# Third-layer scores: one 128-column product in place of two 64-column products side by side

**Trace summary.** How to read it: one execution, slowest core, us unless ns; L and a number is a source line. 1 busy time by engine, 2 the same in 40 slices (tenths; PEclk the granted TensorE clock), 3 DMA queues, 4 the chain that set the end, 5 groups by cost and what they waited for, 6 DMA issues and landing times.

```text
span 307.5 us, 4100 instructions; the slowest of 8 cores (304.8 to 307.5 us)
## 1 busy us (share of the span) xinstructions
PE 296.8 (97%) x1455; PEld 182.9 (59%) x1455; DVE 208.6 (68%) x339; ACT 138.4 (45%) x262; POOL 12.1 (4%) x17
## 2 busy tenths in 40 slices
PE   8799999999999999999989999999999999999996
PEld 6344544466665445644567656656654778667885
DVE  4216523899987764457888876956249988775874
ACT  3340321454423442465745667522366545527531
POOL 1000100001111001000000000000000000000022
PEclk9799999999999999999999999999999999999999
DMA  6999999999999999998765876004999765000000
GB/s 141 354 317 282 356 314 340 320 334 329 268 336 330 316 283 311 286 277 284 258 247 194 270 247 240 11 2 139 321 307 310 296 215 198 0 2 1 0 2 34
DMA packets 11824, 69.75 MB, mean 227 GB/s; under 512 B 1446, under 2 KB 2470, under 8 KB 3996
## 3 DMA queue, kind: packets, MB, share of 16 engines
q1 hardware_dynamic: 11648, 69.34, 69.2%
q10 hardware_dynamic: 156, 0.14, 0.2%
HBM read 69.22 MB, written 0.26 MB: 226 GB/s over the span
## 4 chain that ended last, share of the span: by engine, by line
PE 68%; DVE 16%; issue 7%; ACT 4%; DMA 3%; SPq 0%; DVEq 0%; ACTq 0%
PE bank L1224 31%; PE bank L1149 6%; PE bank L1155 6%; PE bank L1162 5%; DVE w_low L758 5%; PE o_banks L1471 4%; PE bank L1307 4%; DMA w_ring<-in_w 3%; PE bank L1178 2%; PE bank L1456 2%; PE bank L1446 2%; DVE small L1024 2%; PE bank L1481 2%; ACT w_high L450 1%; DVE small L1036 1%
## 5 line engine op out<-in xcount | busy, mean ns | idle before, releaser
L758 DVE TENSOR_TENSOR w_low<-w_ring,w_high 128x2048 fp32r<-128x2048 f32 x28 | 63.9, 2287 | 8.8 <-ACT w_high L450 8.5
L450 ACT ACTIVATE w_high<-w_ring 128x1024 fp32r<-128x1024 f32 x56 | 55.6, 1048 | 0.0
L1224 PE MATMUL bank<-w_ring,l_rows 128*128 128x512 f32 x112 | 51.9, 600 | 0.7 <-ACT l_rows L500 0.7
L1224 PE MATMUL bank<-w_ring,oT 128*128 128x512 f32 x112 | 52.2, 600 | 0.1
L1224 PEld LDWEIGHTS bank<-w_ring,l_rows 128*128 128x128 f32 x112 | 20.0, 190 | 21.4 <-issue 21.1
L1224 PEld LDWEIGHTS bank<-w_ring,oT 128*128 128x128 f32 x112 | 19.8, 190 | 19.5 <-issue 18.3
L504 ACT ACTIVATE qT<-bank 128x512 f32<-128x512 f32 x25 | 14.8, 593 | 32.3 <-PE bank L1307 32.3
L550 ACT ACTIVATE s_sb<-s_sb 128x256 f32<-128x256 f32 (+1 forms) x24 | 11.7, 489 | 32.2 <-DVE s_sb L1025 32.1
L1224 PE MATMUL bank<-w_ring,cT 128*128 128x512 f32 x48 | 22.4, 593 | 0.0
L1307 PEld LDWEIGHTS bank<-identity,rows 128*128 128x128 f32 x128 | 15.6, 140 | 11.3 <-issue 6.9
L466 ACT ACTIVATE small<-small 128x1 f32<-128x1 f32 (+1 forms) x21 | 6.2, 295 | 31.3 <-DVE small L772 22.5
(11 more groups left out here) (184 smaller groups left out, 414.2 us busy)
## 6 DMA issues: line engine op xcount, KB each, us to landing
w_ring<-in_w SPq DMA_DIRECT2D x61, 1024.0 KB, 10.5
w_ring<-in_w SPq DMA_DIRECT2D x2, 512.0 KB, 8.7
packed<-in_packed SPq DMA_DIRECT2D x1, 512.0 KB, 24.1
bias_F<-in_biasF SPq DMA_DIRECT2D x2, 256.0 KB, 16.8
up_F<-in_upF SPq DMA_DIRECT2D x2, 256.0 KB, 7.7
gate_w<-in_gF SPq DMA_DIRECT2D x1, 504.0 KB, 19.3
up_F<-in_upF SPq DMA_DIRECT2D x1, 448.0 KB, 24.7
x<-in_x SPq DMA_DIRECT2D x1, 256.0 KB, 3.5
```

The source lines that it names most:

```text
L450: nc.scalar.activation(high_area(n)[:, half], ring[n % RING][:, half], ACT.Copy).then_inc(w_hi, 1)
L758: nc.vector.tensor_tensor(low_area(n), ring[n % RING][:, :], high_area(n).bitcast(F32), ALU.subtract).then_inc(w_lo, 1)
L1224: ins = nc.tensor.matmul(dst, lhs(c), w[:, c, :], start=first and c == 0, stop=last and c == KC - 1)
```

**Starting point.**

| what | value |
|---|---|
| median of three runs | 309.32 us (308.02 to 309.65) |
| the profiled execution: own time, span of its slowest core | 309.35 us, 307.5 us |
| spans of the cores | 304.8 to 307.5 us |
| busy: PE, PEld (weight loads, overlap PE) | 296.8 us (97%), 182.9 us (59%) |
| busy: DVE, ACT | 208.6 us (68%), 138.4 us (45%) |
| chain that ended last | PE 68%, DVE 16%, issue 7%, ACT 4%, DMA 3% |
| granted TensorE clock of the slowest core | 0.994 |

**Task.**

```python
def _L3_xattn_ref(latents, context, Wq, Wk, Wv, Wo):
    ...
    hidden_states = jnp.concatenate([context, latents], axis=1)
    q = (latents @ Wq).reshape(b, q_len, N_KV_HEADS, N_GROUPS, HEAD_DIM)
    k = (hidden_states @ Wk).reshape(b, kv_len, N_KV_HEADS, HEAD_DIM)
    v = (hidden_states @ Wv).reshape(b, kv_len, N_KV_HEADS, HEAD_DIM)
    scale = 1.0 / math.sqrt(HEAD_DIM)
    scores = jnp.einsum('bqhgd,bkhd->bhgqk', q, k) * scale
    attn = jax.nn.softmax(scores.astype(jnp.float32), axis=-1).astype(q.dtype)
    out = jnp.einsum('bhgqk,bkhd->bqhgd', attn, v)
    out = out.reshape(b, q_len, N_HEADS * HEAD_DIM)
    return out @ Wo
...
x = x + _L3_xattn_ref(_layernorm(x, axis=-1), ctx_4096, L3_xattn_Wq, L3_xattn_Wk, L3_xattn_Wv, L3_xattn_Wo)
```

**Modification.** In the third layer, each quarter of a group's scores is one product with 128 stationary columns (64 queries of two heads of a batch, which lie side by side in `q`) that fills all 128 rows of the bank. The columns, the moving keys, the bank and the semaphores stay the same. A group has 4 products in place of 8, the layer 32 in place of 64. The scores of the first two layers (L1456) stay as they are.

```diff
                             for j in range(4):
                                 at = (g // 2) * 2 * P + (j // 2) * P
-                                for h in range(2):
-                                    ins_ = nc.tensor.matmul(score_bank[h * S:(h + 1) * S, j * P:(j + 1) * P], q[:, j * P + h * S:j * P + (h + 1) * S],
-                                                           kT[0][:, at:at + P], start=True, stop=True)
+                                ins_ = nc.tensor.matmul(score_bank[:, j * P:(j + 1) * P], q[:, j * P:(j + 1) * P],
+                                                       kT[0][:, at:at + P], start=True, stop=True)
                             ins_.then_inc(s_full, 1)
```

**Estimate beforehand.** TensorE was taken to set the pace in the third layer's second half. Five groups saving 0.15 us each give 0.75 us, one early group perhaps 0.15 more, 0.9 at most: 308.6 us expected, range 307.4 to 309.9.

**Effect.** Run time went down by 0.51%.

| | before | after |
|---|---|---|
| median of 20 runs each, on the same chips | 309.02 us | 308.00 us |
| ratio of the undisturbed runs, 95% interval | | 0.9949 (0.9929 to 0.9970) |
| profiled execution: own time, span of its slowest core | 309.35, 307.5 us | 306.05, 304.3 us |
| spans of the cores | 304.8 to 307.5 us | 303.1 to 304.3 us |
| PE busy, records | 296.8 us, 1455 | 293.0 us, 1391 |

The medians are over all runs, one before and five after of 329 us or more (the slow state; without these five the median after is 307.46 us), while the ratio leaves these out and is the number to go by: 0.51% faster, 1.6 us. The two spans differ by 3.2 us, which is more than that: core 3, the slowest before, was granted a clock of 0.994 over its span, and the row PEclk of its page shows a 7 in the second of 40 slices, at the start of the kernel.

A forecast was written before the change was run, and what follows sets the result against it.

The forecast's parts named there:

- Where the change acts: Second half of the third layer, from 252 us on: TensorE sets the pace and five groups' scores lie on the chain.
- That the two halves already overlapped, so nothing is halved: Third layer's scores: sixteen records in 1.02 us are 64 ns each, one alone lasts 278 ns; time cannot halve.
- The price of a group's wide scores: Third layer: a group's scores fall from 1.02 to about 0.87 us, read from the value products and transposes.
- The sum: Third layer: five groups on the chain, 0.15 us saved in each, give 0.75 us; nothing is added elsewhere.
- One early group that VectorE waits for: First three groups of the third layer: one whose scores VectorE waits for may give 0.15 us more.
- The way to a slower kernel: Third layer's scores: wide loads don't hide, eight at 190 ns take 1.52 us; 311.8 us; slower by over 0.5%: chance 0.07.
- the outcome of over 0.5%: Whole kernel: faster by more than the half per cent that counts as faster, chance 0.13.

**Why the prediction was half right.**

**The cause.** The kernel is 0.51% faster (ratio 0.9949, interval 0.9929 to 0.9970) because TensorE no longer turns from full-width products (128 stationary columns) to half-width ones (64) and back in each of the third layer's eight groups of scores. A turn there and back cost 0.33 us: 0.13 us within the scores' own piece of the chain of waits (1.02 to 0.89 us) and 0.19 us in the piece of the product behind them (0.42 to 0.23 us). Five of the groups lie where TensorE sets the pace, and the stretch from the fourth group's scores to the kernel's last addition went from 51.17 to 49.54 us on core 0, 1.63 us. The halves themselves were not slow: each product shows as two records, and in the steady run a pair of half-width records, side by side, took 109 ns and a wide record takes 112. With every second of a group's four quarters wide, so that each group turned twice, the kernel was slower than with all quarters in halves, ratio 1.0081 (1.0056 to 1.0106); with two quarters in halves first and two wide behind them, so that it turned once, a group's scores and the record behind them took 1.46 us against 1.44 with all in halves.

At a turn the weight load is what starts late: the full-width load behind the halves began 208 ns after the last pair of products had begun, while behind a wide product it begins 2 ns after. The Trainium skill's page "TensorEngine Tiling (Array Packing)", section Tiling Modes, states that changing the tiling mode drains TensorE. The traces agree in that a turn costs time at both ends: 94 ns at the way in, 35 within the scores and 201 ns at the way out. That the late load waits for a drain is not shown here (it starts 72 ns before the modelled end of the last half-width record); the runs show that it goes with the change of width.

Point by point:

- **Where the change acts: right.** The prediction put five groups on TensorE's part of the chain; all of the gain lies there.
- **That the two halves already overlapped, so nothing is halved: right, for a reason that was too weak.** The prediction set 64 ns a record against the 278 ns that one lasts; but wide records last 275 ns too and start every 112. What shows it is 64 against 112, and a test: sixteen half-width records took 1.02 us, and 1.51 with all products of one head put ahead of those of the other, so that neighbours lay on the same side.
- **The price of a group's wide scores, about 0.87 us from what the transposes and value products take: right.** Measured 0.89.
- **The sum, five groups on the chain times 0.15 us saved in each: the step that failed.** It counted only the scores' own piece and took every neighbour as unchanged ("the operands, the bank and the waits are the same"). The product behind the scores was 0.19 us shorter in each group, 0.97 us in five, more than the 5 x 0.13 = 0.65 us of the scores. The sum was mis-sized by a term that was left out: 1.63 us in place of 0.75 to 0.9. The clue stood in the trace of before: in the chain, the one record of a query product (L1155) behind the scores took 0.42 us, while the four records (L1149) behind it took 0.93, or 0.23 each.
- **One early group that VectorE waits for, 0.15 us more: wrong.** From the products just ahead of the third layer to the scores of its fourth group the kernel took 39.01 us before and 39.03 after. What the prediction took for a wait for the scores was VectorE's own split of weights (L758, 2.29 us): its reading of the scores (L1024) starts as that ends, and the chain shows the split as a short piece and 2.15 us of "issue".
- **The way to a slower kernel, wide loads that don't hide, at 190 ns for each of eight: right to set aside.** A load's record lasts 192 ns, but one starts every 112 ns, and so does a record of the scores. It was closer than it looked: with each wide product cut into two of 64 keys, the records stayed 112 ns apart and a group's scores took 1.73 us.
- **The time.** 308.6 us (307.4 to 309.9) was said and the median is 308.0, within the range; that it came so close is luck, as the ratio, the number to go by, puts it at 307.4 (0.9949 x 309.02), on the lower edge. The gain was forecast as 0.25% and came out as 0.51% (0.30 to 0.71), and the outcome of over 0.5%, on whose edge it lies, had been given a chance of 0.13.

**What to carry to other kernels.**

Before pricing a product of another shape, look at the pieces of the chain in front of it and behind it: a record that takes longer than others of its shape (0.42 against 0.23 us) can show a cost that its neighbour causes. Here products of half width side by side were as fast as one of full width while they ran (109 and 112 ns), so what counted was how often the stream turned between widths: about 0.33 us each time there and back, and only where TensorE set the pace. If both widths must be used in a stage, put all products of one width together: with two quarters of a group wide, its scores and the record behind them took 1.46 us with the widths apart and 1.80 in alternation.

**What the runs showed of the hardware beyond what was expected.**

- A turn to half-width float32 products and back costs 0.33 us, most of it (0.2 us) in the full-width product behind them. Where that belongs to another line, the cost does not show on the line that causes it.
- In the wide scores a full-width float32 load starts every 112 ns, whether 128 or 64 columns are streamed for each. The Trainium skill's page "TensorE: Matmul & The Clock Gate", section LDWEIGHTS (loading the stationary operand), gives columns / 1.2 as the time of a load in ns; for 128 columns that is an estimate of 107, and the 112 ns between loads agree within 5%, while the record of one load lasts 192 ns.
- Records of half-width products on different sides start 6 to 7 ns apart; on the same side, 109 ns.
